# A four-layer graph network on one core: raw weight tiles taken as two stationary tiles of 64 columns

## The edit

Each 128x128 weight tile in `whole` is used as two stationary tiles of 64 columns, and each writes its 64 partitions of the same PSUM columns. The moving operand is the same for both.

```diff
                     for n in range(KC):
                         b = FILL[i, n // HC][0]
                         last = k == KC - 1 and n % HC == HC - 1
-                        ins = t.matmul(psum[b][:, n % HC * N:(n % HC + 1) * N],
-                                       raw[:, u % RAW, c, n * P:(n + 1) * P], wide[:, k, :], start=False, stop=last)
+                        for lo in (0, P // 2):
+                            col = n * P + lo
+                            ins = t.matmul(psum[b][lo:lo + P // 2, n % HC * N:(n % HC + 1) * N],
+                                           raw[:, u % RAW, c, col:col + P // 2], wide[:, k, :], start=False, stop=last)
                         if last:
                             ins.then_inc(full[b], 1)
```

## The computation

```python
h = jnp.maximum(_layernorm(x, axis=-1), 0.0)
...
q = x @ wq.T + bq
k = x @ wk.T + bk
v = x @ wv.T + bv
q2 = (q @ wiq.T + biq).reshape(N, H, D).transpose(1, 0, 2)
k2 = (k @ wik.T + bik).reshape(N, H, D).transpose(1, 0, 2)
v2 = (v @ wiv.T + biv).reshape(N, H, D).transpose(1, 0, 2)
mask = _build_mask(edge_index, edge_type, edge_type_weights, x.dtype)
scores = jnp.einsum('hnd,hmd->hnm', q2, k2) * scale + mask[None]
attn = jax.nn.softmax(scores, axis=-1)
...
return out @ wo.T + bo
```

## Where the time went without the edit

| | before |
|---|---|
| time, median of three runs | 193.06 us |
| time of the profiled execution | 192.76 us |
| span of the profile | 191.0 us |
| TensorE matmuls (PE) busy | 182.6 us (96%) |
| TensorE weight loads (PEld) busy | 134.8 us (71%) |
| VectorE (DVE) busy | 153.3 us (80%) |
| ScalarE (ACT) busy | 119.5 us (63%) |
| granted TensorE clock | 1.00 of full speed |
| HBM read | 53.03 MB, 280 GB/s over the span |

### Profiler output for the unedited kernel

How to read it: one execution, slowest core, us unless ns; L and a number is a source line. 1 busy time by engine, 2 the same in 40 slices (tenths; PEclk the granted TensorE clock), 3 DMA queues, 4 the chain that set the end, 5 groups by cost and what they waited for, 6 DMA issues and landing times.

```text
span 191.0 us, 2899 instructions
## 1 busy us (share of the span) xinstructions
PE 182.6 (96%) x1068; PEld 134.8 (71%) x1068; DVE 153.3 (80%) x210; ACT 119.5 (63%) x173; POOL 8.9 (5%) x28
## 2 busy tenths in 40 slices
PE   7699999999999999999999799999999999999983
PEld 3499955767776999777766287667776675766761
DVE  4545499999999469798799969999789984995731
ACT  3362488998863516579799089872499933791421
POOL 7820000000000000000000000000000000000000
PEclk9999999999999999999999999999999999999999
DMA  5999999999999077799649916899949999200002
GB/s 133 376 290 383 418 425 422 417 393 407 389 317 364 15 247 268 237 434 427 261 137 420 365 69 220 287 398 384 353 151 429 384 381 431 106 0 0 0 0 82
DMA packets 8600, 53.59 MB, mean 281 GB/s; under 512 B 1126, under 2 KB 1126, under 8 KB 2828
## 3 DMA queue, kind: packets, MB, share of 16 engines
q1 hardware_dynamic: 8588, 53.42, 73.3%
HBM read 53.03 MB, written 0.39 MB: 280 GB/s over the span
## 4 chain that ended last, share of the span: by engine, by line
PE 76%; DVE 11%; ACT 6%; DMA 5%; issue 1%; SPq 0%; DVEq 0%
PE bank L764 47%; PE bank L830 13%; DVE w_lo L437 7%; PE bank L865 4%; ACT late L376 3%; DMA raw<-in_weights 3%; DMA x<-in_x 2%; PE bank L854 2%; PE bank L1050 2%; PE bank L1033 1%; PE bank L741 1%; ACT w_hi L310 1%; PE bank L992 1%; DVE stats L477 1%; PE bank L729 1%
## 5 line engine op out<-in xcount | busy, mean ns | idle before, releaser
L437 DVE TENSOR_TENSOR w_lo<-raw,w_hi 128x1024 fp32r<-128x1024 f32 x84 | 97.8, 1219 | 5.5 <-ACT w_hi L310 5.1
L310 ACT ACTIVATE w_hi<-raw 128x1024 fp32r<-128x1024 f32 x84 | 82.8, 1050 | 20.2 <-DMA raw<-in_weights 20.1
L764 PE MATMUL bank<-w_hi,a_hi 128*96 128x512 f32 x160 | 53.4, 400 | 0.0
L764 PE MATMUL bank<-w_lo,a_hi 128*96 128x512 f32 x160 | 52.2, 393 | 0.0
L764 PE MATMUL bank<-w_hi,a_lo 128*96 128x512 f32 x160 | 50.6, 393 | 0.0
L764 PEld LDWEIGHTS bank<-w_hi,a_lo 128*96 128x96 f32 x160 | 25.8, 161 | 11.2
L764 PEld LDWEIGHTS bank<-w_lo,a_hi 128*96 128x96 f32 x160 | 25.8, 161 | 11.0
L764 PEld LDWEIGHTS bank<-w_hi,a_hi 128*96 128x96 f32 x160 | 24.8, 162 | 9.5 <-DVE w_lo L437 0.2
L830 PE MATMUL bank<-qk,raw 128*128 128x96 f32 x256 | 29.4, 275 | 0.0
L830 PEld LDWEIGHTS bank<-qk,raw 128*128 128x128 f32 x256 | 29.0, 192 | 0.3 <-ACT qk L350 0.2
L454 DVE TENSOR_TENSOR a_lo<-bank,a_hi 128x384 fp32r<-128x384 f32 (+1 forms) x15 | 7.9, 540 | 5.7 <-ACT a_hi L328 5.6
(11 more groups left out here) (155 smaller groups left out, 135.1 us busy)
## 6 DMA issues: line engine op xcount, KB each, us to landing
raw<-in_weights SPq DMA_DIRECT2D x45, 1024.0 KB, 6.3
raw<-in_weights SPq DMA_DIRECT2D x10, 512.0 KB, 9.5
x<-in_x SPq DMA_DIRECT2D x2, 192.0 KB, 3.4
out_x<-x SPq DMA_DIRECT2D x2, 192.0 KB, 2.1
ev<-in_biases SPq DMA_DIRECT2D x3, 48.0 KB
packed_i<-in_packed SPq DMA_DIRECT2D x1, 41.5 KB, 8.0
late<-in_edge_rows SPq DMA_DIRECT2D x1, 13.0 KB
```

The costliest lines, as they stand in the source:

```text
L310: a.activation(w_hi[:, s % RING, :], raw[:, u % RAW, c, :], ACT.Copy).then_inc(hi_ready, 1)
L437: v.tensor_tensor(w_lo[:, s % RING, :], raw[:, u % RAW, c, :], w_hi[:, s % RING, :].bitcast(f32), ALU.subtract).then_inc(raw_used[u % RAW], 1)
L764: return t.matmul(psum[banks[j]][0:N, :], lhs[:, slot, k, :], rhs[:, (s0 + k) % RING, hcols(j)], start=start, stop=stop)
```

## On the chip

Run time went down by 0.58%.

Twenty executions of the changed kernel have a median of 192.51 us (190.85 to 196.66), against 193.03 us of the kernel before, also in twenty. The ratio is 0.9942, with a 95% interval of 0.9919 to 0.9965: a gain of about 0.6%, or 1.1 us. The ratio compares averages (about 192.1 and 193.2 us), so its gain is larger than the difference of the two medians. It leaves out five executions of the changed kernel, from 193.72 to 196.66 us, that lie over 1.5% above its fastest and whose clocks are 0.974 to 0.991.

A forecast was written before the change was run, and what follows sets the result against it. The prediction took TensorE to bound both product stretches. It counted the query's 2.4 us as almost entirely lost and the key product's 1.8 us as mostly kept: 193.06 - 1.8 = 191.3 us, range 189.7 to 193.2.

The forecast's parts named there:

- The pace: Both products: two halves of 64 stationary columns at 47 ns each take 94 ns, where one whole tile took 112.
- The query's gain: Query product: falls from about 14.4 to 12.0 us, but the 2.4 us are lost almost entirely waiting for the next weights.
- The key product's gain: Key product: three pieces at 3.0 instead of about 3.6 us bring the following load and softmax forward by 1.8 us.
- few tenths: Chain after the key product: shifts as a whole, perhaps losing a few tenths of a us.
- The way to the slower side that I named: Both products: halves don't overlap, 84 ns a record, query 7.1 and key 5.3 us more, some 205 us; slower by over 2%: 0.06.

## Afterwards

### Why the prediction was right, and what it missed

The main cause of the measured 1.1 us: the key product gets faster and its gain reaches the end, but in nine of 15 executions the early finished query makes TensorE wait, its clock falls to half, and part of the gain goes back, 1.3 us by the medians. With the key product changed alone the kernel took 191.23 us, against 193.57 of the kernel before beside it (ratio 0.9859, where the whole change has 0.9942); with the whole change the six executions whose mean clock is 0.997 or more have a median of 191.15 us, and the nine at 0.990 to 0.991 one of 192.46.

The pace. I expected two halves to take 94 ns where a whole tile took 112, from the matmuls of the attention heads, which already had this form. They take 88 (64 records in 2.81 us): right, and a little better. What makes the pace is that neighbouring matmuls use different halves of the array. With only the key product split, and its tiles in the order left, left, ... right, right, a record took 72 ns and the kernel 197.6 us. The Trainium skill, page "TensorEngine Tiling (Array Packing)", Key Properties, states that different tiles can load weights and multiply in parallel; the 44 against 72 ns agree with that.

The query's gain. I expected its 2.4 us to be lost almost entirely, since the next product's weights do not come sooner. They did not, and part of the query's speed was lost even earlier, in waits of 0.85 and 0.37 us for its own weights. With eight matmuls on zeros put into the wait, which held the clock up, the next product's thirteenth matmul began at 27.29 us against 27.47 before: 0.2 us were left. With the query changed alone, the one execution at full clock took 193.29 us, beside 193.31 to 195.51 of the kernel before.

What I missed is what the idle engine does next. The prediction had TensorE wait longer and counted that as free. It waited 2.13 us for the low part of the next weights, after the two shorter waits, and then the granted clock was 0.50 from 24 to 26 us. The next product's first twelve matmuls took 4.76 us (1.14 and 3.62). From there on TensorE is the bound, so the delay stayed: the key product began 1.28 us late. So the mis-sized step is the query's: its term was put at about zero, and in the profile it is a loss of 1.28 us ahead of the key product. Filling the wait with these eight matmuls kept the clock at 1.00 and brought those twelve matmuls to 3.26 us (1.15 and 2.11), with the weights arriving as late as ever; that is what shows the clock, and not the weights, as the cause of the late key product. The Trainium skill, page "TensorE: Matmul & The Clock Gate", Part 1, says of the clock that "the default state is throttled, and activity releases the throttle", between 1.2 and 2.4 GHz; this trace agrees, with 0.50 and 1.00 as its levels.

What the fall costs at the end is known less well. The two groups of executions differ by 1.3 us, but with the wait filled the span fell by only 0.7 us (190.6 to 189.9) and the median to 192.14 us; two of those four executions, with clocks of 0.997 and 1.000, still took 192.59 and 192.79 us. So something other than this fall can cost as much, and it stays open. It stays open too why the clock stayed up in six of 15 executions of the same instructions.

The key product's gain. I put it at 1.8 us: three faster pieces free a raw buffer sooner, the load behind the third comes sooner by as much, and the softmax with it. With the key product changed alone, the third piece ends 2.0 us sooner than before (71.80 against 73.80), and ScalarE takes up the load behind it at 76.98 us where it did at 78.78: 1.80 us, as forecast. But that load is no longer on the chain, which now runs through the one behind the second piece. VectorE, at work without a gap from 75.14 to 80.70 us, comes to the later weights at 78.43 and not 79.88, and the softmax begins 1.54 us sooner. The 0.26 us between are the "few tenths" that the prediction allowed for, though not from a path that it named. The span fell by 1.5 us (191.0 to 189.5); the median fell by 2.3, since the kernel before was slower beside it (193.57) than in its profiled execution (192.76).

The total, 191.3 us, is about that of the executions whose clock stays up (191.15); the measured median, 192.51, lies 1.2 us above it, about the size of the missed term. It is still within the range because the range left 1.9 us of room above the sum, not because the fall of the clock was foreseen. The way to the slower side that I named, halves that don't overlap, is real but was not this kernel's case: it is what the order by halves does.

### What to carry to other kernels

For a float32 product with 128 stationary and 96 moving columns, two tiles of 64 stationary columns were faster than one of 128 (88 against 112 ns), but only in alternation (144 ns without). Make a stage faster only where something waits for it: ahead of a stage whose data come at a fixed time it buys idle time, and idle time of TensorE can cost the clock for the matmuls behind it. So measure the two parts of such a change apart; here the better kernel is the one that splits only the key product.

### What the runs showed that was not expected

- The executions of one kernel can fall in two groups by their clock, with medians of 191.15 and 192.46 us and no difference in its instructions. A single profile shows only one of the groups, so the clock of every execution is to be read beside its time.
- 64 stationary columns in the same half took 72 ns a record, only a third less than 112 for 128 columns, although the weight load's record shrank from 192 ns (the mean before) to 137.
- Eight matmuls that compute nothing shortened the way from the next product's first matmul to its thirteenth from 6.06 us (22.69 to 28.75) to 4.58 (22.71 to 27.29).
